# A gated recurrent cell over 49 blocks of nodes, computed by node or by feature

### Which function is being tuned?

```python
a_in = _seg_mean(feat_in[src], dst, N)
a_out = _seg_mean(feat_out[dst], src, N)
a = jnp.concatenate((a_in, a_out), axis=1)
...
gi = a @ w_ih.T + b_ih
gh = h @ w_hh.T + b_hh
...
r = jax.nn.sigmoid(i_r + h_r)
z = jax.nn.sigmoid(i_z + h_z)
n = jnp.tanh(i_n + r * h_n)
return (1.0 - z) * n + z * h
```

### What was edited?

The cell is computed with features on the partitions and 512 nodes at a time. `GW = 4` blocks make a group, 13 groups in all, the last with one block. Banks 0 to 7 get fixed parts: 0 the turned h, 1 and 2 the weighted sums by node and then, in the same banks, their transposes, 3 the new state turned back, 4 to 7 the gates r, z, the input's part of n and h's part of n. The weights are the stationary operand, hT and aT the moving one, 512 columns a product; nine products make the gates of a group. The gate biases lie as columns and go in as the bias operand of ACT's Sigmoid and Tanh, one of them in a DVE operation; the product of one row is gone, and so is the second copy of h by node, since DVE subtracts from `hT`. The new state is transposed back by PE and then added to `X`. hT, aT, rz, nn, gt and new have two buffers each, and PE's list is put as a pipeline: the rows of group g+1, the gates of g, the transposes of g+1, the turning back of g-1. ACT's and DVE's lists follow the same order. SP issues six loads of 128 single values for the biases in place of two rows, and DVE adds two columns.

The diff, with the removed lines of the three long pieces, unchanged lines and the list of semaphore names left out:

```diff
@@ -121,7 +121,6 @@
         sort_ki, sort_vi = AR(0, SC).bitcast(i32), AR(SC, SC).bitcast(i32)
         pad_k, pad_s = (AR(33600 + 128 * t, 116)[0:112].bitcast(i32) for t in range(2))
         pad_row = AR(33856, LW)[0:1]
-        gru_b = AR(37248, 768)[0:1].rearrange("p (t n) -> p t n", t=2)
 
 
         iotarep = AR(21952, 2048).bitcast(bf16).rearrange("p (v r) -> p v r", r=32)
@@ -153,8 +152,12 @@
         turned = [AR(34752 + 256 * t, 256).bitcast(bf16) for t in range(4)]
 
 
-        a2, aT, rz, hb = (AR(512 * t, 512).rearrange("p (u k f) -> p u k f", u=2, k=2) for t in range(4))
-        nn, gt, hT = (AR(2048 + 256 * t, 256).rearrange("p (u f) -> p u f", u=2) for t in range(3))
+        GW = 4
+        GROUPS = -(-NB // GW)
+        a2, hb = (AR(1024 * t, 1024).rearrange("p (k x f) -> p k x f", k=2, x=GW) for t in range(2))
+        aT = [AR(2048 + 1024 * t, 1024).rearrange("p (k n) -> p k n", k=2) for t in range(2)]
+        rz = [AR(4096 + 1024 * t, 1024).rearrange("p (k n) -> p k n", k=2) for t in range(2)]
+        hT, nn, gt, new = ([AR(6144 + 1024 * v + 512 * t, 512) for t in range(2)] for v in range(4))
 
 
         TAB = AR(0, NB * RW).rearrange("p (b f) -> p b f", f=RW)
@@ -248,7 +251,8 @@
         def W(name):
             return Wt[:, W_names.index(name), :]
 
-        gate_b = sb("gate_b", [1, 4 * D], f32)
+        gate_b = sb("gate_b", [P, 2, 3], f32)
+        gate_sum = sb("gate_sum", [P, 2], f32)
 
         PS = ctx.enter_context(nc.psum_tensor("PS", [P, 8, 512], f32))
         PSf = PS[:, :, :].rearrange("p b f -> p (b f)")
@@ -330,7 +334,9 @@
             for n, name in enumerate(vec_names):
                 sp.dma_start(vec[:, n, :], a[name].partition_broadcast(P)).then_inc(s["vec_loaded"], 16)
             for t, name in enumerate(("L2_gnn_b_ih", "L2_gnn_b_hh")):
-                sp.dma_start(gru_b[:, t, :], a[name].rearrange("(o n) -> o n", o=1)).then_inc(s["grub_loaded"], 16)
+                for k in range(3):
+                    sp.dma_start(gate_b[:, t, k:k + 1], a[name][k * P:(k + 1) * P].rearrange("(p o) -> p o", o=1))\
+                      .then_inc(s["grub_loaded"], 16)
             for n, name in enumerate(W_names):
                 sp.dma_start(Wt[:, n, :], a[name]).then_inc(s["w_loaded"], 16)
             sp.dma_start(wih[:, :, :], a["L2_gnn_w_ih"].rearrange("(t p) n -> p t n", p=P)).then_inc(s["w_loaded"], 16)
@@ -747,26 +753,41 @@
...
+
+            def cell_rows(g):
+                w = min(GW, NB - GW * g)
+                act.wait_ge(s["gru_h"], g + 1)
+                need(act, "gru_new", g - 1)
+                c_.activation(hT[g % 2][:, 0:w * P], PS[:, 0, 0:w * P], ACT.Copy).then_inc(s["gru_hT"], 1)
+                need(act, "gru_a2", 2 * g)
+                for t, name in ((0, "L2_gnn_b_in"), (1, "L2_gnn_b_out")):
+                    for x in range(w):
+                        last = c_.activation(hb[:, t, x, :], V(name), ACT.Copy, scale=has[:, t, GW * g + x:GW * g + x + 1])
+                    last.then_inc(s["gru_hb"], 1)
+
+            def cell_turned(g):
+                w = min(GW, NB - GW * g)
+                need(act, "gru_gates", 3 * (g - 1))
+                for k in range(2):
+                    act.wait_ge(s["gru_a2T"], 2 * g + k + 1)
+                    c_.activation(aT[g % 2][:, k, 0:w * P], PS[:, 1 + k, 0:w * P], ACT.Copy).then_inc(s["gru_aT"], 1)
+
+            act.wait_ge(s["gru_src"], 1)
+            cell_rows(0)
+            cell_turned(0)
+            for g in range(GROUPS):
+                w = min(GW, NB - GW * g)
+                if g + 1 < GROUPS:
+                    cell_rows(g + 1)
+                need(act, "gru_new", g - 1)
+                for x, step in ((0, 1), (1, 3)):
+                    act.wait_ge(s["gru_gates"], 3 * g + step)
+                    c_.activation(rz[g % 2][:, x, 0:w * P], PS[:, 4 + x, 0:w * P], ACT.Sigmoid, bias=gate_sum[:, x:x + 1])\
                       .then_inc(s["gru_rz"], 1)
...
+                act.wait_ge(s["gru_pre"], g + 1)
+                c_.activation(nn[g % 2][:, 0:w * P], nn[g % 2][:, 0:w * P], ACT.Tanh, bias=gate_b[:, 0, 2:3]).then_inc(s["gru_n"], 1)
+                if g + 1 < GROUPS:
+                    cell_turned(g + 1)
...
@@ -1031,37 +1052,63 @@
...
+            def cell_rows(g):
+                w = min(GW, NB - GW * g)
+                need(pe, "gru_hT", g)
+                need(pe, "gru_aT", 2 * g)
+                for x in range(w):
+                    for t in range(SPLIT):
+                        last = t_.matmul(PS[:, 0, x * P:(x + 1) * P], X3[:, GW * g + x, t, :], ident16[:, :], start=(t == 0),
+                                         stop=(t == SPLIT - 1))
+                last.then_inc(s["gru_h"], 1)
+                for k, (name, agg) in enumerate((("L2_gnn_W_in", AT), ("L2_gnn_W_out", AT1))):
+                    for x in range(w):
+                        n = GW * g + x
+                        last = t_.matmul(PS[:, 1 + k, x * D:(x + 1) * D], agg[:, n * P:(n + 1) * P], W(name), start=True, stop=True)
+                    last.then_inc(s["gru_a"], 1)
+
+            def cell_turn(g):
+                for k in range(2):
+                    pe.wait_ge(s["gru_a2"], 2 * g + k + 1)
+                    for x in range(min(GW, NB - GW * g)):
+                        last = t_.transpose(PS[:, 1 + k, x * P:(x + 1) * P], a2[:, k, x, :], ident[:, :])
+                    last.then_inc(s["gru_a2T"], 1)
+
+            def cell_gates(g):
+                w = min(GW, NB - GW * g) * P
+                pe.wait_ge(s["gru_hT"], g + 1)
+                need(pe, "gru_rz", 2 * g)
+                need(pe, "gru_pre", g)
+                h1 = hT[g % 2][:, 0:w]
+                for at, lo, alone in ((7, 2 * D, True), (4, 0, False), (5, D, False)):
+                    t_.matmul(PS[:, at, 0:w], whh[:, lo:lo + D], h1, start=True, stop=alone)
+                for k in range(2):
+                    pe.wait_ge(s["gru_aT"], 2 * g + k + 1)
+                    for at, lo in ((4, 0), (6, 2 * D), (5, D)):
+                        last = t_.matmul(PS[:, at, 0:w], wih[:, k, lo:lo + D], aT[g % 2][:, k, 0:w], start=(at == 6 and k == 0),
+                                         stop=(k == 1))
+                        if k == 1:
+                            last.then_inc(s["gru_gates"], 1)
+
+            def cell_back(g):
+                pe.wait_ge(s["gru_new"], g + 1)
+                need(pe, "gru_done", g)
+                for x in range(min(GW, NB - GW * g)):
+                    last = t_.transpose(PS[:, 3, x * P:(x + 1) * P], new[g % 2][:, x * P:(x + 1) * P], ident[:, :])
+                last.then_inc(s["gru_back"], 1)
+
...
+            cell_rows(0)
+            cell_turn(0)
+            for g in range(GROUPS):
+                if g + 1 < GROUPS:
+                    cell_rows(g + 1)
+                cell_gates(g)
+                if g + 1 < GROUPS:
+                    cell_turn(g + 1)
+                if g >= 1:
+                    cell_back(g - 1)
+            cell_back(GROUPS - 1)
...
@@ -1287,10 +1334,8 @@
             link(v_.tensor_copy(low_qi[:, :], low_q[0:1, :]))
             link(v_.tensor_copy(low_bi[:, :], low_b[0:1, :]))
 
-            dve.wait_ge(s["grub_loaded"], 32)
-            link(v_.tensor_tensor(gate_b[:, 0:2 * D], gru_b[:, 0, 0:2 * D], gru_b[:, 1, 0:2 * D], ALU.add))
-            link(v_.tensor_copy(gate_b[:, 2 * D:3 * D], gru_b[:, 0, 2 * D:3 * D]))
-            link(v_.tensor_copy(gate_b[:, 3 * D:4 * D], gru_b[:, 1, 2 * D:3 * D]))
+            dve.wait_ge(s["grub_loaded"], 96)
+            link(v_.tensor_tensor(gate_sum[:, :], gate_b[:, 0, 0:2], gate_b[:, 1, 0:2], ALU.add))
 
 
             link(v_.memset(cnt_out[:, :], 0.0))
@@ -1545,29 +1590,45 @@
...
+            def cell_rows(g):
+                for t in range(2):
+                    dve.wait_ge(s["gru_a"], 2 * g + t + 1)
+                    dve.wait_ge(s["gru_hb"], 2 * g + t + 1)
+                    need(dve, "gru_a2T", 2 * (g - 1) + t + 1 if g >= 1 else 0)
+                    for x in range(min(GW, NB - GW * g)):
+                        b = GW * g + x
+                        last = v_.scalar_tensor_tensor(a2[:, t, x, :], PS[:, 1 + t, x * D:(x + 1) * D], inv[:, t, b:b + 1],
+                                                       hb[:, t, x, :], ALU.mult, ALU.add)
+                    last.then_inc(s["gru_a2"], 1)
+
+            def cell_added(g):
+                w = min(GW, NB - GW * g)
+                blk = slice(GW * g, GW * g + w)
+                dve.wait_ge(s["gru_back"], g + 1)
+                v_.tensor_tensor(X[:, blk, :], X[:, blk, :], PS[:, 3, 0:w * D].rearrange("p (x f) -> p x f", f=D), ALU.add)\
+                  .then_inc(s["gru_done"], 1)
+
+            cell_rows(0)
+            for g in range(GROUPS):
+                if g + 1 < GROUPS:
+                    cell_rows(g + 1)
+                w = min(GW, NB - GW * g) * P
+                h1, n1, g1, new1 = (v[g % 2][:, 0:w] for v in (hT, nn, gt, new))
```

(53 more changed lines are left out.)

25 lines of the change are left out of this document (1 added, 24 removed).

### Where does the old version spend its time?

One profiled execution on the slowest core, in us unless ns is written; L12 is line 12 of the kernel. 1 busy time (PEld: TensorE's weight loads), 2 busy tenths in 40 slices (PEclk: granted clock), 3 DMA queues, 4 the chain that ended last, 5 costly groups with the idle time before them and its releaser, 6 DMA issues.

```text
span 8544.8 us, 89874 instructions
## 1 busy us (share of the span) xinstructions
PE 4661.4 (55%) x36502; PEld 3828.2 (45%) x36603; DVE 3737.1 (44%) x4157; ACT 1540.6 (18%) x2886; POOL 3406.9 (40%) x3463
## 2 busy tenths in 40 slices
PE   6999599699599999774122222223322222222223
PEld 6999488488388555442122222222212222222222
DVE  8999600787400222223343334334533343343337
ACT  3555200000000333211011111111011111111111
POOL 1221000000000000002777777777457777777772
PEclk9999899899799999766566666666656666666666
DMA  4333354244345344000344444444314444444442
GB/s 153 125 128 130 126 200 196 92 195 179 134 196 195 134 147 150 16 0 19 90 113 119 110 111 116 117 111 111 81 39 111 111 117 115 111 113 120 111 108 56
DMA packets 650820, 1005.40 MB, mean 118 GB/s; under 512 B 68633, under 2 KB 526337, under 8 KB 634650
## 3 DMA queue, kind: packets, MB, share of 16 engines
q1 hardware_dynamic: 539434, 763.51, 26.6%
q0 software_dynamic: 111120, 238.43, 11.6%
HBM read 661.35 MB, written 341.93 MB: 117 GB/s over the span
## 4 chain that ended last, share of the span: by engine, by line
POOL 36%; PE 30%; issue 13%; DVE 8%; ACT 1%; DMA 1%; DVEq 0%; SPq 0%; ACTq 0%
POOL arena L651 35%; PE PS L916 14%; PE PS L1012 6%; PE PS L906 3%; PE PS L994 2%; POOL segment_terms L635 1%; PE PS L1057 1%; DVE arena L1471 1%; PE PS L1062 1%; PE PS L1063 1%; PE PS L1047 1%; PE PS L1059 1%; PE PS L955 0%; PE PS L1118 0%; DVE arena L1689 0%
## 5 line engine op out<-in xcount | busy, mean ns | idle before, releaser
L651 POOL DMA_INDIRECT arena<-table,arena x3136 | 3006.8, 959 | 955.8 <-issue 955.8
L1096 PE MATMUL PS<-ident,arena 128*32 128x128 f32 x392 | 101.8, 414 | 2993.8 <-DMA arena<-table,arena 2993.8
L1096 PEld LDWEIGHTS PS<-ident,arena 128*32 128x32 f32 x392 | 42.6, 131 | 3016.9 <-DMA arena<-table,arena 3004.8
L916 PE MATMUL PS<-arena 128*128 128x256 bf16 (+1 forms) x11025 | 1188.4, 270 | 0.0
L916 PEld LDWEIGHTS PS<-arena 128*128 128x128 bf16 x11025 | 1058.4, 98 | 119.0
L785 ACT ACTIVATE arena<-PS 128x396 f32<-128x396 f32 (+1 forms) x1078 | 523.8, 490 | 3234.7 <-PE PS L1118 3233.6
L1118 PEld LDWEIGHTS PS<-arena 128*128 128x128 f32 x6272 | 886.1, 227 | 9.3 <-issue 3.1
L1118 PE MATMUL PS<-arena 128*128 128x132 f32 x6272 | 885.0, 312 | 2.9 <-DVE arena L1614 2.9
L1592 DVE TENSOR_TENSOR arena<-arena,PS 32x512 f32<-32x512 f32 x98 | 66.2, 675 | 1807.8 <-PE PS L1096 1807.8
L635 POOL DMA_INDIRECT segment_terms<-arena,bias_idx x98 | 95.0, 970 | 1866.1 <-DVE arena L1710 1837.4
L856 PE MATMUL PS<-arena 128*128 128x49 bf16 x7936 | 804.3, 278 | 24.2 <-DVE arena L1319 21.8
(11 more groups left out here) (348 smaller groups left out, 4822.4 us busy)
## 6 DMA issues: line engine op xcount, KB each, us to landing
arena<-counts SPq DMA_DIRECT2D x93, 3136.0 KB, 10.2
segment_sums<-arena SPq DMA_DIRECT2D x98, 2176.0 KB, 10.0
counts<-arena SPq DMA_DIRECT2D x31, 3136.0 KB, 9.4
arena<-counts SPq DMA_DIRECT2D x36, 2048.0 KB, 7.9
arena<-table,arena POOLq DMA_INDIRECT x3136
arena<-counts SPq DMA_DIRECT2D x12, 1792.0 KB, 7.3
table<-arena SPq DMA_DIRECT2D x2, 3332.0 KB, 14.4
arena<-segment_terms SPq DMA_DIRECT2D x98, 64.0 KB, 10.3
```

The source lines that it names most:

```text
L651: g_.indirect_dma_start(out=ring[n % RING][:, i, :], out_offset=None, in_=table_d[j][:, :], in_offset=bass.IndirectOffsetOnAxis(ap=other[: ...
L916: last = t_.matmul(PS[:, bank, 0:w], X3[:, blk, t, :], AB[b][:, blk, cols], start=(blk == 0 and t == 0), stop=final and not own)
```

### What were the times without the change?

| | us |
|---|---|
| median of 3 runs | 8556.89 (8553.47 to 8562.0) |
| profiled execution, its own time | 8546.63 |
| its span in the profile | 8544.8 |
| the cell's stretch in it, 3471.0 to 3947.2 | 476.2 |

### What was predicted before the run?

Hand-overs, with no engine full, were taken to bound the cell. PE work 138.7, idle 18, ends 7.3 and 3.5, low clock 3.5 make 171 us for 476; 8546.6 less 305, plus 10.3 offset, gives 8252 us, range 8221 to 8306.

### Faster or slower?

The edit saved 3.6% of the run time.

| | before | after |
|---|---|---|
| median, us | 8555.2 (8552.2 to 8562.0) | 8247.8 (8242.8 to 8254.7) |
| span of the profiled execution | 8544.8 | 8240.9 |
| start and end of the cell in it | 3471.1, 3947.2 | 3473.9, 3641.0 |
| the cell | 476.1 | 167.1 |

The ratio is 0.964, its 95% interval 0.9623 to 0.9657: 307 us less. The forecast was 8252. The cell takes 309 us less in the profile, and the spans differ by 304: the cell begins 2.8 us later, and the steps behind it take 4599.9 us where they took 4597.6, so they kept their times, as the prediction asked.

The account below looks back on a forecast made before the run.

Parts of the forecast that it names:

- PE's work of a group: In the cell, PE's products and transposes for four blocks at full clock: 11.6 us.
- The one uncovered wait: PE's rows of g+1 wait for ACT's aT copies of g behind the Tanh: 1.5 us idle a pass.
- Start and end: Ends of the cell: 7.3 us uncovered start, about 3.5 end; 3.5 more taken for low clock at the start.
- The covers: In the pipeline, PE's waits for a2 (4.6 us to spare) and the state of g-1, and ACT's new wait, are hidden.
- The bias loads at 0: Six bias loads on SP's queue ahead of the cell could cost 0 to 13 us; 0 taken.
- The clock: Mean granted clock in the cell over 0.9; half clock throughout would make the stage 291 us.
- The rival of a swinging clock: In the cell, idle time costs low-clock stretches each pass, 20 to 41 us in all: 8272 to 8293; chance 0.20.
- most of the gain is to come from idle time: In the cell, PE's work falls over all blocks, but removed idle time gives most of the 305 us.
- the third rival: Shared banks lock each group to its whole chain without overlap: 21.7 us a group, stage 266, 8347 us; chance 0.04.

Follow-up runs that it names:

- the last version: Changed kernel with split aT wait, aT copied ahead of the Tanh, first group's products of h before the first transposes: 8220.7 us, ratio 0.9616; again 8235.3 us.
- The pipelined node form: Kernel before in its own form, nodes on the partitions, with overlap alone put in over four buffer sets: 8287.4 us, ratio 0.968, stage 212.3 us.
- the form alone: Changed kernel with every operation kept but groups run one after the other on all engines: 8310.5 us, ratio 0.971, stage 231.9 us.

### Why was the prediction right, and where it was not?

The time, 8247.8 against 8252, and the stage, 167.1 against 171, came close. That the time came within 4 us is in part luck: the stage was 4 us shorter than the sum, the rest of the profiled execution 5 us longer, and the median lay 5 us above that execution where 10 were taken. By the steps of the sum:

- *PE's work of a group*, 11.6 us: measured 12.85 - 1.15 = 11.7. Right. The gates take 7.73 from 3614.34 to 3622.07, to the hundredth.
- *The one uncovered wait*, 1.5 us a pass, behind the aT copies: the place was right, it measures 1.15. The Sigmoid and the Tanh were taken too short (0.69 and 0.71; 0.59 assumed for both), yet from the first Sigmoid's start to PE's next it takes 4.08 us (3620.61 to 3624.69), where the sum has 4.25. ACT begins an operation before the last one's end: the Tanh at 3622.86, 0.59 after the Sigmoid that takes 0.69, and two copies take 1.07 in a row. The rest of the difference is that PE's last transposes are shown until 3623.54, 0.16 longer than the 0.44 taken for them.
- *Start and end*, 7.3 and 3.5: the start takes 6.75 to the second rows, the end 4.6 from PE's last gate product (3636.40) to 3641.0, as DVE is then still at the group before. The sum also counts twelve idle times of 1.5 where eleven passes have one. The low clock of the first pass cost 2.7 us (15.51 against 12.85; the turning back that it lacks only lengthens its wait, 1.58 in place of 1.15), where 3.5 were taken. Right in kind, and the low clock is removable, as the last version shows.
- *The covers.* PE waits 3.2 us for the turning back, at the end alone, and not for a2 but at the start. ACT's new wait for the state of g-1 is paid, 15.2 us in all, and the cover of 4.6 us a pass hid it. Right.
- *The bias loads at 0.* SP issues each of the six in 0.43 us, and stores the list at 43.6 us:

```profile
L338 SPq DMA_DIRECT2D gate_b<-in_L_gnn_b_ih_dram x3: 431/432/433, 32.6 to 33.6; - x3
L338 SPq DMA_DIRECT2D gate_b<-in_L_gnn_b_hh_dram x3: 432/432/432, 34.1 to 35.0; - x3
```

```profile
L345 SPq DMA_DIRECT2D edge_rows<-arena x1: 377/377/377, 43.6 to 43.6; - x1
```

The list's wait for DVE is 5.2 us now where it was 7.5, so it absorbs most of what they cost (the store stood at 42.7 before), and the cell starts within the spread of the other kernels.
- *The clock.* 0.98 against "over 0.9". The rival of a swinging clock fell: at 1.15 us of idle time no pass after the first lost clock, and a swing came when the idle time was drawn out to 3.09 us. The Trainium skill, TensorE: Matmul & The Clock Gate, section "A second HAM failure mode: psum-queue depth-cycling", tells of a bf16 kernel that went round the PSUM banks with 512 columns and swung between the two levels from frequent short idling. With float32 and one idle time of 1.15 us in a pass over the eight banks this trace doesn't show that.

One sentence failed: "most of the gain is to come from idle time". PE's idle time fell from 131 us (476.2 - 345.1) to 19 (167.1 - 147.8), 112 of the 309 us. The other 197 are busy time. The pipelined node form gives an estimate of its parts: the old products need 208.5 us at full clock, so 137 of the 345 were the price of the low clock. The new ones need 142.8, the busy time of the last version at 1.00, so 66 are less work, and 5 us of low clock are left. So the 309 us are 112 of idle time, some 131 of clock and 66 of work. The clock records, laid against PE's busy time, say nearly the same: 262 us busy at half clock before and 6.5 after, so 128 of clock and 70 of work. The prediction's sum built the new stage up from PE's prices and never split what the old one lost, so it could give the time without the split. The runs show that either overlap alone (-264) or the form alone (-244) gets most of the idle time and most of the clock back. The clock was not lost to idle time alone: 39 us of it are the one-row products' in the form before.

The lock that the third rival described was priced at 266 us for the stage at full clock. The run without overlap took 232: most groups 18.7 us, not 21.7. In its group from 3568.12 (18.49 us) the gates begin after 6.07 us, not 7.3, since PE makes the products of h while ACT copies aT, which the rival's sum put one behind the other; the new state is done 3.7 us behind the gates, not 5.3, since the first Sigmoid is done and DVE's first operation runs while PE still makes gates; and the next rows start 1.0 behind it, not 1.4, since they don't wait for the addition.

### What carries over to other kernels?

Where PE alternates with other engines in turns, look at its idle time and its granted clock together: part of the idle time can cost twice, once as itself and once for the clock that the work behind it loses. Here the clock fell behind the gaps of the cell's start and in the runs with waits of 2.7 us and more; the waits of 1.15 to 1.26 us a pass left it at 1.00 where no one-row products stood among them. An edit that fills the gaps gets both back, so two such edits don't add up. In a pipeline, put each wait just ahead of the first instruction that needs it: here one wait that stood ahead of the transposes of h, which don't need it, cost 15 us over the stage.

### What did the hardware show beyond what was expected?

- A one-row product costs weight-load time twice. In a stream of full float32 products of 512 columns one takes 0.86 us, and the loads of the next weights (0.19 us) stand inside it; a one-row one and the full one behind it take 1.05 each, and in the trace of that run the loads of both start only with their products.
- In the kernel before, one-row products in place of full ones held the clock down in the gates and cost 57 us with the load time that they expose (one execution with all rows, 476.1 against 419.0 for the stage), although PE was shown fully busy where the clock fell.
- Two ACT operations in a row take less than the sum of their lengths: eight bias rows of 0.39 us 2.43, two copies of 0.59 us 1.07.
- The sum of the idle time didn't decide the clock: with two blocks a group PE was idle for 33.5 us in waits of about 1.26 us at a mean clock of 1.00; with waits of 3.09 us, 41.9 us in all, the mean was 0.92.
- Six loads of 128 single float32 values cost SP no more to issue (0.43 us each) than the loads of 128 rows.
